# The second block's encoding ahead of the row work in the text tiles of an embedding and two-layer kernel

**Profile.** One profiled execution on the slowest core, in us unless ns is written; L12 is line 12 of the kernel. 1 busy time (PEld: TensorE's weight loads), 2 busy tenths in 40 slices (PEclk: granted clock), 3 DMA queues, 4 the chain that ended last, 5 costly groups with the idle time before them and its releaser, 6 DMA issues.

```text
span 1031.2 us, 14744 instructions
## 1 busy us (share of the span) xinstructions
PE 947.7 (92%) x4658; PEld 466.2 (45%) x4658; DVE 693.9 (67%) x1549; ACT 455.6 (44%) x780; POOL 373.4 (36%) x492
## 2 busy tenths in 40 slices
PE   3393589999999999999999999999999999999998
PEld 2151344544544454445445444544545444444443
DVE  6979978676677668676766776586768454444432
ACT  3783453434444444444444444444434455354321
POOL 3899689750192048007401910570084000000000
PEclk9997599999999999999999999999999999999999
DMA  8750122223222333332222224233222233322512
GB/s 270 257 148 13 28 66 63 67 62 67 62 67 61 77 69 88 73 74 66 61 66 61 66 61 94 58 82 87 61 61 62 62 79 90 78 62 62 123 42 62
DMA packets 184548, 81.39 MB, mean 79 GB/s; under 512 B 171840, under 2 KB 175040, under 8 KB 184512
## 3 DMA queue, kind: packets, MB, share of 16 engines
q1 hardware_dynamic: 184512, 80.94, 32.2%
HBM read 18.00 MB, written 20.97 MB: 38 GB/s over the span
## 4 chain that ended last, share of the span: by engine, by line
PE 47%; DVE 21%; ACT 10%; issue 8%; POOL 6%; DMA 4%; SPq 2%; DVEq 0%; ACTq 0%; POOLq 0%
PE psB L418 8%; PE psB L420 8%; PE psB L419 8%; PE psA L402 6%; PE psA L404 6%; PE psA L403 6%; DVE s L819 4%; DMA h_rows_lo<-s_lo 3%; DVE hrow L965 3%; PE psT L437 3%; ACT z L610 3%; DVE prod L811 2%; DVE s_lo L826 2%; DVE prod L807 2%; SPq L276 1%
## 5 line engine op out<-in xcount | busy, mean ns | idle before, releaser
L402 PE MATMUL psA<-w_hi,s_hi 128*128 128x512 f16 x640 | 243.6, 381 | 1.9 <-DVE w_lo L789 1.8
L404 PE MATMUL psA<-w_hi,s_lo 128*128 128x512 f16 x640 | 243.2, 380 | 0.0
L403 PE MATMUL psA<-w_lo,s_hi 128*128 128x512 f16 x640 | 243.2, 380 | 0.0
L418 PE MATMUL psB<-w_hi,z_hi 128*128 128x512 f16 x624 | 237.7, 381 | 3.7 <-DVE w_lo L789 3.7
L419 PE MATMUL psB<-w_lo,z_hi 128*128 128x512 f16 x624 | 237.7, 381 | 0.0
L420 PE MATMUL psB<-w_hi,z_lo 128*128 128x512 f16 x624 | 237.7, 381 | 0.0
L580 ACT ACTIVATE s_hi<-s 128x256 f16<-128x256 f32 x160 | 66.3, 414 | 236.5 <-DVE s L819 235.1
L610 ACT ACTIVATE z<-hrow,row_mean 128x1024 f32<-128x1024 f32 x80 | 91.9, 1148 | 137.6 <-DVE row_mean L946 69.5
L1284 POOL TENSOR_TENSOR zg<-zp,ones 128x80 f32<-128x80 f32 x16 | 6.1, 384 | 352.9 <-PE psT L437 352.8
L953 DVE SCALAR_TENSOR_TENSOR hrow<-psB,ws,hrow 128x512 f32<-128x512 f32 x80 | 59.7, 746 | 84.0 <-PE psB L420 83.8
L826 DVE TENSOR_TENSOR s_lo<-s,s_hi 128x256 f16<-128x256 f32 x160 | 85.3, 537 | 29.4 <-ACT s_hi L580 29.4
(11 more groups left out here) (207 smaller groups left out, 1335.4 us busy)
## 6 DMA issues: line engine op xcount, KB each, us to landing
out<-hrow SPq DMA_DIRECT2D x39, 512.0 KB, 3.1
tok<-in_L_attn_weight SPq DMA_DIRECT2D x8, 512.0 KB, 6.6
tok<-in_L_ffn_w_ortho SPq DMA_DIRECT2D x6, 512.0 KB, 4.2
w_hi<-in_L_ffn_base_packed SPq DMA_DIRECT2D x1, 2048.0 KB, 10.7
s<-in_L_attn_mask SPq DMA_DIRECT2D x3, 512.0 KB, 7.6
z_parts<-in_L_attn_mask SPq DMA_DIRECT2D x3, 512.0 KB, 6.2
idx<-in_x_txt SPq DMA_DIRECT2D x8, 129.0 KB, 3.3
idx<-in_x_txt SPq DMA_DIRECT2D x8, 128.0 KB, 3.2
```

The lines of the kernel that those rows point to most:

```text
L402: pe.matmul(psA[:, h, :], hi, wh, start=(k == 0), stop=False)
L403: pe.matmul(psA[:, h, :], hi, wl, start=False, stop=False)
L404: mm = pe.matmul(psA[:, h, :], lo, wh, start=False, stop=(k == KT - 1))
L418: pe.matmul(psB[:, h, :], z_cols[0][:, k, :], wh, start=(k == 0), stop=False)
```

**Starting point.**

- median of 3 runs: 1036.73 us (1034.87 to 1037.28)
- the profiled execution, its span: 1032.88 us, 1031.2 us
- TensorE busy: 947.7 us, 92%
- VectorE busy: 693.9 us, 67%
- ScalarE busy: 455.6 us, 44%
- GpSimd busy: 373.4 us, 36%
- TensorE busy from 300 to 800 us (text tiles): 97.8 to 98.6 us of each 100
- TensorE busy from 800 to 1000 us (token tiles): 100.0 us of each 100

**Reference program.**

```python
def text(char_codebook, idx):
    chars = char_codebook[idx]
    chars_m1 = jnp.roll(chars, 1, axis=1).at[:, 0, :].set(0.0)
    chars_m2 = jnp.roll(chars, 2, axis=1).at[:, :2, :].set(0.0)
    trigrams = chars * jnp.roll(chars_m1, 1, axis=-1) * jnp.roll(chars_m2, 2, axis=-1)
    hdc = 0.7 * trigrams + 0.3 * chars
    return jnp.einsum('ts,bsd->btd', decay_matrix(512), hdc)      # 0.95 ** (t - s), rows sum to 1

h = jnp.concatenate([token_kernel(...), text(codebook, x_txt)], axis=1)
h = h + jnp.einsum('bsk,nk->bsn', layernorm(h), weight * block_mask)
h = h + jnp.einsum('bsi,oi->bso', layernorm(h), dequantised + ortho)
```

**Change tried.** In text tiles, except the first two of the kernel, VectorE now runs the first block's `low` and the second block's products and scan (`slot_out(0)`, `slot_in(1)`) before `rows_low`, and the second block's `low` right after the row mean. ScalarE runs the first block's `high` and the second block's copy before `rows_high`, and the second block's `high` right behind it. TensorE, GpSimd and the DMA queues keep their order.

```diff
@@ ScalarE, tile @@
                 tile00, tile01 = (isinstance(g, int) and (g, j) == (0, n) for n in range(2))
+                ahead = kind == "text" and not tile00 and not tile01
+                if ahead:
+                    slot_out(0)
+                    slot_in(1)
                 if not tile00:
                     rows_high(g, q, j, i, col)
-                if kind != "token":
+                if ahead:
+                    slot_out(1)
+                elif kind != "token":
                     slot_out(0)
 
                 std(1 if tile00 else 0, i, j)
...
-                slot_in(1)
-                if not tile01:
+                if not ahead:
+                    slot_in(1)
+                if not tile01 and not ahead:
                     slot_out(1)
@@ VectorE, tile @@
                 col = j if text else TILES
+                ahead = kind == "text" and not (first and j < 2)
+                if ahead:
+                    slot_out(0)
+                    slot_in(1)
                 if not first or j > 0:
                     rows_low(j, i, col)
                     statistics(0, i)
                 if first and j == 0:
                     low_nibbles()
-                if kind != "token":
+                if kind != "token" and not ahead:
                     slot_out(0)
+                if ahead:
+                    slot_out(1)
...
                 tile01 = first and j == 1
-                if not tile01:
+                if not tile01 and not ahead:
                     slot_in(1)
                     slot_out(1)
```

**Effect.** Change in run time: +1.3%.

The changed kernel takes 1048.82 us in the median (1045.80 to 1054.51) against 1037.01 us for the kernel before in the same comparison: a ratio of 1.0132 (95% interval 1.0111 to 1.0153), slower by about 12 us, or 1.3%, where about 14 us of gain had been forecast. The profiled execution took 1045.80 us.

The account below looks back on a forecast made before the run. TensorE was taken as the bound in the steady text tiles, with one regular gap. At most 16 us (14 x 1.15) gained, with 2 us allowed for long VectorE operations, gave 1022.5 us, range 1018 to 1032.

Parts of the forecast that it names:

- The gap goes: Even text tiles: second block's product could end near 530 us, before the third gather due at 533.8; at most 16 us gained.
- The slack: End of an odd tile: fourth block's product comes 0.8 us later, and 1.1 us of slack before the next gather takes it.
- The allowance: 2 us allowed for VectorE operations that run long in some tiles.
- The cause of the old gap: Even tiles: row work starts only when transposed rows have come, after 3.58 us of idle VectorE; gap worth about 1.15 us.
- The way to slower that it named: Row chain slips 2.4 us instead of 0.8, next tile's first gather stalls 1.3 us in 28 tiles: 1057 us; slower 0.07.

**Why the prediction was wrong.**

In a text tile TensorE runs four gathers of codebook columns, 5.51 us apart, and a gather waits for VectorE's product of the gather before it. Between the products VectorE does the row work: the row operation (`rows_low`), two residuals and the low part of `z`, which is the second half-precision part of the second layer norm's result.

The main cause: in every fourth text tile (j = 0) GpSimd builds a token group, and there VectorE operations with both inputs in SBUF run long. The change started the row work later, so that the low part of `z` began inside a 2.34 us GpSimd operation and took 2.77 us instead of 1.23; the fourth block's product stood behind it, and the next tile's first gather stalled for 2.57 us, seven times. With those two operations exchanged in these tiles the changed kernel took 1025.29 us instead of 1048.82; with GpSimd's doublings and copies left out of all token groups but the first it took 1022.45. The kernel before took 1037.01 us in the comparison of the changed kernel and 1035.05 in that of these two.

**The gap goes: right.** In the kernel before, the third gather of an even tile (j = 0 or 2) waited for the second block's product. The prediction held that this product, put ahead of the row work, would end long before the third gather, and give 14 x 1.15 = 16 us. In the changed kernel the third gather is 11.01 us behind the first in both kinds of even tile, and all 13 gaps, 15.1 us in all, are gone; the fourteenth even tile, the first with the new order, had none.

**The slack: the step that failed.** The prediction read from an odd tile that the fourth product would come 0.8 us later and had 1.1 us of slack, and took this for all tiles. In the kernel before, a j = 0 tile looked like this, its first gather at 477.65 us:

```profile
477.65 0.27 PE L389 MATMUL psG<-hot,cb 128*128 128x256 f16 x1
...
491.50 0.74 DVE L975 SCALAR_TENSOR_TENSOR hrow<-psA,ln,hrow 128x512 f32<-128x512 f32 x1
...
493.47 0.76 DVE L819 TENSOR_TENSOR_SCAN s<-decay,s,prod 128x256 f32<-128x256 f32 x1
...
497.62 1.23 DVE L958 SCALAR_TENSOR_TENSOR z_parts<-z,z_parts 128x1024 f16<-128x1024 f32 x1 [1.08 <-ACT z_parts L690]
...
497.66 1.78 POOL L1296 TENSOR_TENSOR Y<-Y,Ut 128x256 f32<-128x256 f32 x1
...
498.76 0.42 DVE L807 TENSOR_TENSOR prod<-c1s,psG 128x256 f32<-128x256 f32 x1
```

Counted from the tile's first gather (387.26 us in the changed kernel), the second residual came at 14.81 us instead of 13.85, only 0.96 later and near the forecast. Then the third block's scan took 1.44 us instead of 0.76, so that the low part of `z` began at 21.60 us instead of 19.97, 1.63 later; it took 2.77 us instead of 1.23, and the fourth product came at 24.29 us instead of 21.11, 3.18 later. The next gather is due 22.03 us behind the first. In the odd tile that the prediction read, GpSimd was idle behind the first 2.5 us. The other tiles bore the shift as predicted: with the old order kept in the j = 0 tiles alone the kernel took 1029.03 us, 6 us below the 1035.05 of before, and had no new stall.

**The allowance: mis-sized by more than ten.** The prediction set 2 us aside for VectorE operations that run long in some tiles. They were in the trace of before (a scan of 2.59 us, a block's low part of 1.92, a row operation of 2.12, all in j = 0 tiles). The stalls took 21.6 us, and the clock behind three of them 4.1 us more.

**The cause of the old gap: told wrongly.** The prediction put the gap down to transposed rows that come late. In the j = 2 tiles they were late because of GpSimd's work two tiles earlier, and in the j = 0 tiles the row work itself ran long beside it: with GpSimd's doublings and copies left out of all token groups but the first, the kernel before had no gap at all and took 1021.59 us, and the change made no gain there (1022.45). The gap and the stall have one source; the change moved VectorE's late operations from the third gather of two tiles in four to the first gather behind one, where they cost more.

**The way to slower that it named: right place, wrong reach.** It had the next tile's first gather stall by 1.3 us in all 28 tiles, if the row work slipped by 2.4 us instead of 0.8. It was that gather, but only behind the seven j = 0 tiles, by 2.57 us of idle.

What bears on which operations run long: the durations (shortest, median, longest, in ns) in the changed kernel from 190 to 800 us, each from the view of its line or its tile. First three with one input in PSUM, then four with both in SBUF:

```profile
L814 DVE TENSOR_TENSOR prod<-c1s,psG x102: 406/410/422, 193.6 to 797.8; 128x256 f32<-128x256 f32 x102
L982 DVE SCALAR_TENSOR_TENSOR hrow<-psA,ln,hrow x50: 745/749/753, 211.9 to 785.0; 128x512 f32<-128x512 f32 x50
L960 DVE SCALAR_TENSOR_TENSOR hrow<-psB,ws,hrow x52: 740/745/752, 191.8 to 797.1; 128x512 f32<-128x512 f32 x52
```

```profile
L965 DVE SCALAR_TENSOR_TENSOR z_parts<-z,z_parts x26: 1215/1306/2776, 192.5 to 791.9; 128x1024 f16<-128x1024 f32 x26
L972 DVE SCALAR_TENSOR_TENSOR hrow<-h_rows_lo,rowscale,hrow x25: 1257/1258/2225, 206.7 to 779.2; 128x1024 f32<-128x1024 f16 x25
L833 DVE TENSOR_TENSOR s_lo<-s,s_hi x102: 412/426/1491, 195.8 to 800.0; 128x256 f16<-128x256 f32 x102
L826 DVE TENSOR_TENSOR_SCAN s<-decay,s,prod x53: 750/752/2170, 200.7 to 798.8; 128x256 f32<-128x256 f32 x53
```

With GpSimd's doublings and copies left out of the changed kernel the low part of `z` took 1226 ns at most. The traces show one operation held back until the other ends. After the change the low part of `z` began inside the GpSimd operation in all seven j = 0 tiles and ended 1.08 to 1.09 us behind it, close to its ordinary 1.23. Before, it began 0.03 to 0.05 us ahead of a GpSimd operation, kept its 1.23 us, and the GpSimd operation took 1.76 to 1.78 us, against 0.73 for one of the same shape with nothing beside it (the 1.78 us row of POOL above). The Trainium skill (SBUF — State Buffer, Who interferes with whom) states that a VectorE instruction with two SBUF inputs contends with a GpSimd instruction that reads SBUF, and the same page of the Trainium skill (SBUF: two separate sides) that whichever starts first gets the shared ports for the whole instruction while the other is blocked. The trace agrees: the later of the two waited in both orders, and no operation with a PSUM input ran longer than 12 ns over its median. That the ports are what they share was not tried apart from leaving the work out.

What stays open is the last 3 us: the median of the changed kernel is 1048.82 us, its profiled execution 1045.80. The mean granted clocks of its four executions, 0.975 at 1045.80 us, 0.974 at 1048.97, 0.973 at 1048.67 and 0.970 at 1054.51, fit a clock that falls behind more of the stalls in some executions than in others, which was not shown stall by stall. The set-up is another candidate: the profiled executions of the six kernels reached the gather behind the first token group between 189.59 and 193.61 us.

**What to carry to other kernels.**

Slack is read in the tightest tile of the loop, not in a clean one: look for the tile in which another engine's work makes ordinary operations long, and take the durations from there. When a chain moves by a microsecond or two, ask which long operation of GpSimd it will now meet, and keep what TensorE waits for ahead of the VectorE operations that can be held up. A gap that leads back to a late transfer can have its cause a tile or two earlier.

**What the runs showed of the hardware.**

In the changed kernel a stall of 2.57 us on TensorE was followed by the lower clock level (1.2 GHz) in three of seven cases, at 412, 603 and 699 us, and cost 1.2 to 1.5 us more there; the gaps of 0.45 to 1.2 us of idle in the kernel before were never followed by it in the text tiles. A VectorE operation of 1.23 us came to 2.77 us, a scan of 0.75 us to 2.59, and 0.42 us to 1.92, beside GpSimd operations of 2.3 to 2.8 us, while VectorE operations with an input in PSUM kept their time to within 12 ns of their median. Which of the two ran long went by which began later: a GpSimd operation of 0.73 us came to 1.78 us when it began 0.04 us behind a VectorE operation of 1.23 us.
